# A first stage in five groups, expert weights split from step 0 on, and late fetches ahead of the stores

## What was changed

Variances come in five groups of batches, (0), (1), (2, 3), (4, 5), (6, 7), in place of four pairs. The load of the attention weights is issued after the first root, and the scaling of Wo moves later on VectorE. ScalarE copies the transposes of batches 6 and 7. In the second stage a sixth job, the second half of batch 0's values, stands ahead of the steps, where it was a job of step 1. The split of weight block 0 stands ahead of the steps and blocks 1 to 7 in steps 0 to 6; later experts' blocks keep their steps. At the end the queue fetches batches 4 to 7 first and stores all eight batches afterwards.

```diff
     SHARED = range(3, 6)
+
+    GROUPS = [(0, 1), (1, 2), (2, 4), (4, 6), (6, 8)]
+    GROUP_OF = [0, 1, 2, 2, 3, 3, 4, 4]
     SLOTS = 4
     with stack:
         x_all = sb("x_all", [P, NT, D])
...
                 act.dma_start(norm_col[:, :], norm_w).then_inc(w_in, 16)
-                act.dma_start(w_raw[:, :, :, :], w_attn).then_inc(w_in, 16)
 
                 def roots(g):
-                    r = slice(g * 2 * TPB, (g + 1) * 2 * TPB)
+                    r = slice(GROUPS[g][0] * TPB, GROUPS[g][1] * TPB)
                     act.wait_ge(var_done, g + 1)
                     act.activation(rstd[:, r], var[:, r], ACT.Abs_reciprocal_sqrt).then_inc(root, 1)
 
                 def scaled(b):
                     s = b % SLOTS
-                    act.wait_ge(nw, 10 * (b // 2 + 1))
+                    act.wait_ge(nw, 10 * (GROUP_OF[b] + 1))
                     if b >= SLOTS:
                         act.wait_ge(xn_stored[s], 16 * (b // SLOTS))
                         act.wait_ge(t_done[b % 2], (b - SLOTS) // 2 + 1)
...
                         act.activation(xt_at[b][:, HI, :, :], t_ps[b % 2][:, :, :], ACT.Copy).then_inc(kept_hi, 1)
 
                 roots(0)
+                act.dma_start(w_raw[:, :, :, :], w_attn).then_inc(wa_in, 16)
+                roots(1)
                 scaled(0)
-                roots(1)
                 scaled(1)
+                roots(2)
                 keep(0)
+                keep(1)
                 scaled(2)
-                roots(2)
+                roots(3)
                 scaled(3)
-                keep(1)
-                roots(3)
-                act.wait_ge(w_in, 64)
-                act.activation(attn_w[:, HI, :, :, :], w_raw[:, 0:3, :, :], ACT.Copy).then_inc(w_hi, 1)
                 scaled(4)
                 keep(2)
+                roots(4)
+                act.wait_ge(wa_in, 16)
+                act.activation(attn_w[:, HI, :, :, :], w_raw[:, 0:3, :, :], ACT.Copy).then_inc(w_hi, 1)
                 scaled(5)
                 keep(3)
                 scaled(6)
                 scaled(7)
+                keep(6)
+                keep(7)
 
             @block.vector
             def _(dve):
...
                        .then_inc(lt_read[s], 1)
 
-                for g in range(3):
-                    measure(2 * g)
-                    measure(2 * g + 1)
+                for g in range(4):
+                    for b in range(*GROUPS[g]):
+                        measure(b)
                     variances(g)
-                    if g == 1:
-                        dve.wait_ge(w_in, 64)
-                        for k in range(KD):
-                            dve.tensor_scalar(w_raw[:, 3, k, :], w_raw[:, 3, k, :], norm_col[:, k:k + 1], None,
-                                              ALU.mult).then_inc(wo_scaled, 1)
                 scaled(3)
                 by_feature(0)
+                scaled(4)
                 measure(6)
                 measure(7)
-                variances(3)
-                scaled(4)
+                variances(4)
                 by_token(0)
                 by_feature(1)
                 scaled(5)
                 by_token(1)
                 by_feature(2)
+                dve.wait_ge(w_in, 48)
+                dve.wait_ge(wa_in, 16)
+                for k in range(KD):
+                    dve.tensor_scalar(w_raw[:, 3, k, :], w_raw[:, 3, k, :], norm_col[:, k:k + 1], None,
+                                      ALU.mult).then_inc(wo_scaled, 1)
                 dve.wait_ge(wo_scaled, KD)
-                dve.tensor_copy(wo_r[:, HI, :, :], w_raw[:, 3, :, :]).then_inc(w_hi, 1)
+                dve.tensor_copy(wo_r[:, HI, :, :], w_raw[:, 3, :, :]).then_inc(wo_hi, 1)
                 by_token(2)
                 by_feature(3)
                 for b in range(4, B):
-                    keep_turned(dve, b)
-                    dve.tensor_copy(turned[b % TURNED].rearrange("p (k n) -> p k n", k=KD), t_ps[b % 2][:, :, :])\
-                       .then_inc(t_read[b % 2], 1)
+                    if b < 6:
+                        keep_turned(dve, b)
+                        dve.tensor_copy(turned[b % TURNED].rearrange("p (k n) -> p k n", k=KD), t_ps[b % 2][:, :, :])\
+                           .then_inc(t_read[b % 2], 1)
                     by_token(b - 1)
                     by_feature(b)
                 by_token(B - 1)
...
 
 
-    FIRST = [("k", 0, 0), ("k", 0, 1), ("q", 0, 0), ("q", 0, 1), ("v", 0, 0)]
+    FIRST = [("k", 0, 0), ("k", 0, 1), ("q", 0, 0), ("q", 0, 1), ("v", 0, 0), ("v", 0, 1)]
     AFTER_GATE = {0: ("kt", 0, 0), 1: ("v", 0, 1), 2: ("u", 0, 0), 3: ("x", 0, 0), 4: ("kt", 0, 1),
                   6: ("x", 0, 1), 7: ("u", 0, 1), 8: ("kt", 0, 2), 9: ("k", 1, 0), 10: ("k", 1, 1),
                   11: ("q", 1, 0), 12: ("q", 1, 1), 13: ("u", 0, 2), 14: ("x", 0, 2), 15: ("x", 0, 3)}
     AFTER_DOWN = {1: ("y", -1, 3), 5: ("y", 0, 0), 9: ("y", 0, 1), 13: ("y", 0, 2), 14: ("v", 1, 0)}
-    SPECIAL = {("gate", 3): None, ("down", 0): ("top", 0, 0), ("gate", 5): ("x", 0, 0)}
+    SPECIAL = {("gate", 1): None, ("gate", 3): None, ("down", 0): ("top", 0, 0), ("gate", 5): ("x", 0, 0)}
 
     def job_of(place, u):
         if (place, u) in SPECIAL:
...
 
-            m = u % SB - 2
+            m = u % SB - 2 if u >= SB else u + 1
             n = u // SB * MI + m
             return n if 0 <= m < MI and n < E * MI else None
...
                             sp.dma_start(zero_rows[:, n * TPB * D:(n + 1) * TPB * D],
                                          y_sb[:, :, :].rearrange("p t d -> p (t d)")).then_inc(zeroed, 16)
+                    if u == 0:
+                        load_weights(2)
                     if u >= 1 and block_of(u - 1) is not None and block_of(u - 1) + 2 < E * MI:
...
                         fetch_f(u - TS - 3)
                     if u % 2 == 0 and (u + 4) // 2 < 2 * NT:
                         load_lb((u + 4) // 2)
-                for n in range(F_EARLY):
-                    store_out(n)
                 sp.wait_ge(dn_done, XS)
                 for n in range(F_EARLY, B):
                     sp.wait_ge(last_out[n - F_EARLY], 16)
                     fetch_f(n)
-                for n in range(F_EARLY, B):
+                for n in range(B):
                     store_out(n)
                 sp.wait_ge(o_out, 16 * B)
...
                 mask(0)
                 gates_log(1)
+                low(0)
                 for u in range(LAST):
                     n = u - AHEAD
...
                 sums_turned(0)
                 gates_left(0)
+                gates_exp(1)
                 evacuate(FIRST[4])
-                gates_exp(1)
                 gates_ln(1)
+                evacuate(FIRST[5])
                 decays(0)
+                weights(0)
                 for u in range(LAST):
                     n = u - AHEAD
```

More of the change, by code:

```diff
@@ L159, in normalise @@
         x_in = [sem(f"x_in{b}") for b in range(B)]
-        w_in, consts, setup = sem("w_in"), sem("consts"), sem("setup")
-        w_hi, w_lo, wo_scaled = sem("w_hi"), sem("w_lo"), sem("wo_scaled")
+        w_in, wa_in, consts, setup = sem("w_in"), sem("wa_in"), sem("consts"), sem("setup")
+        w_hi, wo_hi, w_lo, wo_scaled = sem("w_hi"), sem("wo_hi"), sem("w_lo"), sem("wo_scaled")
         st, aggr, var_done, root, nw = sem("st"), sem("aggr"), sem("var_done"), sem("root"), sem("nw")
@@ L247, in finish_root @@
                     pool.tensor_scalar(shift[:, r], shift[:, r], -1.0, None, ALU.mult).then_inc(nw, 1)
+                pool.memset(f32(q_st[0]), 0.0).then_inc(setup, 1)
                 finish_root(0)
-                pool.memset(f32(q_st[0]), 0.0).then_inc(setup, 1)
                 finish_root(1)
                 pool.memset(f32(q_st[1]), 0.0).then_inc(setup, 1)
-                finish_root(2)
-                finish_root(3)
+                for g in range(2, len(GROUPS)):
+                    finish_root(g)
                 for b in range(KEPT):
@@ L262, in _ @@
                                        ALU.subtract).then_inc(w_lo, 1)
-                pool.wait_ge(w_hi, 2)
+                pool.wait_ge(wo_hi, 1)
                 pool.tensor_tensor(wo_r[:, LO, :, :], w_raw[:, 3, :, :], f32(wo_r[:, HI, :, :]),
@@ L325, in variances @@
                 def variances(g):
-                    first, last = g * 2 * TPB, (g + 1) * 2 * TPB
+                    first, last = GROUPS[g][0] * TPB, GROUPS[g][1] * TPB
                     dve.wait_ge(st, last)
@@ L335, in scaled @@
                     s = b % SLOTS
-                    dve.wait_ge(nw, 10 * (b // 2 + 1))
+                    dve.wait_ge(nw, 10 * (GROUP_OF[b] + 1))
                     if b >= SLOTS:
@@ L429, in _ @@
                 turn(1)
-                pe.wait_ge(w_in, 64)
+                pe.wait_ge(w_in, 48)
                 for b in range(B):
@@ L1478, in _ @@
                 make(FIRST[4])
+                make(FIRST[5])
                 for u in range(LAST):
```

## The computation

```python
xn = _layernorm(x)                       # x: (8, 512, 256)
# attention: 16 heads of 16, chunks of 128 tokens, a state carried from chunk to chunk
q = silu(xn @ Wq.T); k = silu(xn @ Wk.T); v = xn @ Wv.T
lf = cumsum of log_sigmoid(xn @ Wf.T + delta) inside each chunk
o  = (q * exp(lf)) @ S + (tril(q @ k.T) * exp(lf_i - lf_j)) @ v
S  = exp(tot) * S + (k * exp(tot - lf)).T @ v
s  = (rms_norm(o) * norm_weight) @ Wo.T
# experts: each takes its 128 best tokens of each batch
affinity = softmax(xn @ gate_w.T);  gating, idx = top_k(affinity.T, 128)
h  = silu(x_in @ w_gate.T) * (x_in @ w_up.T)          # x_in = xn[idx], 1024 hidden
out.at[idx].add(gating * (h @ w_down.T))
return x + s * silu(out)
```

## The kernel as it stood

| what | value |
|---|---|
| median of 3 runs | 893.77 us (892.22 to 895.04) |
| profiled execution, its own time | 893.34 us |
| span of the profiled execution | 891.6 us |
| TensorE busy | 800.4 us, 90% of the span |
| VectorE / ScalarE / GpSimd busy | 566.5 / 498.7 / 429.0 us |
| granted TensorE clock, mean | 0.952 of full speed |
| chain that ended last, by engine | PE 64%, DVE 8%, POOL 7%, ACT 5%, DMA 5%, issue 5% |

### Its profile

How to read it: one execution, slowest core, us unless ns; L and a number is a source line. 1 busy time by engine, 2 the same in 40 slices (tenths; PEclk the granted TensorE clock), 3 DMA queues, 4 the chain that set the end, 5 groups by cost and what they waited for, 6 DMA issues and landing times.

```text
span 891.6 us, 15824 instructions
## 1 busy us (share of the span) xinstructions
PE 800.4 (90%) x5648; PEld 682.0 (76%) x5648; DVE 566.5 (64%) x1027; ACT 498.7 (56%) x1165; POOL 429.0 (48%) x383
## 2 busy tenths in 40 slices
PE   1665799999999999999999999999999999999930
PEld 1443578888888888888888888888888888888830
DVE  5685455657855775557665766568656766556575
ACT  4654755566546664665556645665566545654431
POOL 5647641656245642566255815563357525470230
PEclk9965699999999999999999999999999999999975
DMA  8756796658667775678576766676667767663947
GB/s 284 283 166 157 206 343 221 159 152 186 194 157 159 188 195 143 150 183 202 154 160 181 156 219 142 164 187 193 157 140 193 195 157 210 162 134 117 277 106 221
DMA packets 132847, 163.89 MB, mean 184 GB/s; under 512 B 11808, under 2 KB 102432, under 8 KB 132640
## 3 DMA queue, kind: packets, MB, share of 16 engines
q1 hardware_dynamic: 119904, 145.00, 55.6%
q0 software_dynamic: 12288, 16.79, 12.1%
q10 hardware_dynamic: 576, 1.09, 0.3%
HBM read 117.48 MB, written 45.35 MB: 183 GB/s over the span
## 4 chain that ended last, share of the span: by engine, by line
PE 64%; DVE 8%; POOL 7%; ACT 5%; issue 5%; DMA 5%; SPq 1%; another core or an unknown queue 1%; DVEq 0%; ACTq 0%; POOLq 0%
PE g_ps L1408 16%; PE y_ps L1434 15%; PE up_ps L1408 15%; PE a_ps L1374 3%; PE o_ps L1398 3%; DMA qk_dram<-qk_r 3%; PE m_ps L1326 3%; PE m_ps L1356 2%; POOL w_r L803 2%; PE m_ps L1334 2%; POOL ffn_dram L833 2%; PE m_ps L1351 1%; POOL xg L821 1%; DMA w_raw<-w_experts 1%; ACT dec_both L971 1%
## 5 line engine op out<-in xcount | busy, mean ns | idle before, releaser
L1434 PE MATMUL y_ps<-w_r,hid_r 128*128 128x256 f32 x1536 | 205.5, 283 | 1.6 <-DVE hid_r L1292 1.6
L1408 PE MATMUL up_ps<-xgt,w_r 128*128 128x512 f32 x768 | 203.8, 400 | 0.0
L1408 PE MATMUL g_ps<-xgt,w_r 128*128 128x512 f32 x768 | 201.6, 398 | 1.0 <-DVE sg L1278 1.0
L1434 PEld LDWEIGHTS y_ps<-w_r,hid_r 128*128 128x128 f32 x1536 | 192.9, 190 | 3.1 <-DVE hid_r L1292 2.3
L1278 DVE SCALAR_TENSOR_TENSOR sg<-sg,g_ps 128x512 f32<-128x512 f32 x128 | 87.6, 685 | 169.2 <-ACT sg L1062 162.5
L803 POOL TENSOR_TENSOR w_r<-w_raw,w_r 128x768 fp32r<-128x768 f32 x64 | 122.3, 1912 | 101.5 <-ACT w_r L991 101.2
L1408 PEld LDWEIGHTS up_ps<-xgt,w_r 128*128 128x128 f32 x768 | 138.2, 188 | 25.9
L1408 PEld LDWEIGHTS g_ps<-xgt,w_r 128*128 128x128 f32 x768 | 135.5, 189 | 24.2 <-DVE sg L1278 0.8
L1062 ACT ACTIVATE sg<-g_ps 128x512 f32<-128x512 f32 x128 | 76.4, 597 | 125.7 <-PE g_ps L1408 121.7
L833 POOL DMA_INDIRECT ffn_dram<-y_sb,idx_all x64 | 105.0, 1640 | 74.7 <-DVE y_sb L1206 58.9
L798 POOL TENSOR_SCALAR_AFFINE_SELECT lb_row<-lb_row 128x1024 f32<-128x1024 f32 x64 | 78.2, 1232 | 95.5 <-DMA lb_row<-lb_tiles 95.4
(11 more groups left out here) (234 smaller groups left out, 950.5 us busy)
## 6 DMA issues: line engine op xcount, KB each, us to landing
lb_row<-lb_tiles SPq DMA_DIRECT2D x64, 512.0 KB, 4.5
w_raw<-w_experts SPq DMA_DIRECT2D x64, 384.0 KB
qk_dram<-qk_r SPq DMA_DIRECT2D x32, 512.0 KB, 4.4
k_st<-qk_dram SPq DMA_DIRECT2D x96, 128.0 KB, 3.3
arena<-qk_dram SPq DMA_DIRECT2D x192, 64.0 KB, 3.4
x_all<-x SPq DMA_DIRECT2D x8, 512.0 KB, 10.3
xn_dram<-xn SPq DMA_DIRECT2D x8, 512.0 KB, 5.5
e_row<-lb_tiles SPq DMA_DIRECT2D x64, 64.0 KB
```

Of the source, the lines that this page charges most:

```text
L1408: mm = pe.matmul(bank[:, :], w_r[:, m, a, at:at + P], xgt[:, b, k, half * 512:(half + 1) * 512], start=(j == 0 and k == 0), stop=(j == len ...
L1434: mm = pe.matmul(y_ps[:, j, :], hid_r[p][:, a, j * P:(j + 1) * P], w_r[:, m, b, DOWN:DOWN + D], start=(m == 0 and q == 0 and j % 2 == 0), ...
```

## Timing with the edit

Change in run time: -0.42%.

The changed kernel takes 889.64 us (median of 8 runs, 889.18 to 891.28), the kernel before 894.19 us in the 8 runs beside it. The ratio is 0.9958, with a 95% interval of 0.9948 to 0.9967: faster by 4.5 us by the medians and 3.8 by the ratio, about a third of the 12 that were forecast, and outside the stated range of 876 to 887. The profiled execution took 889.70 us, with a span of 888.0.

A forecast was written before the change was run, and what follows sets the result against it. TensorE was taken to set the pace from step 8 of the second stage to the end of the expert work, with the tail behind it. 893.8 - 2.5 - 3.5 - 5.5 = 882.3, say 882 us; range 876 to 887.

The forecast's parts named there:

- the tail: End of the kernel: fetches of batches 4 to 7 issued earlier close a 7.12 us gap, crowded stores return 1.6; 5.5 us net.
- the first stage: Start of the kernel: first variances no longer wait for the second batch, x loads get through earlier; 2.5 us gain.
- the weight splits: Second stage, early steps: earlier splits of the first eight blocks, with the value job out of step 1, gain 3.5 us.
- the long middle: Step 8 to end of expert work: TensorE busy 642.04 of 645 us, so its end moves as much as its start.
- The way to a slower kernel: Steps 0 to 6 and end: early weight blocks make ScalarE and GpSimd wait, held-back stores end last; some 897 us, chance 0.04.

## Looking back

### Why the prediction was wrong

The kernel became 4.5 us faster by the medians (889.64 against 894.19 us; ratio 0.9958, interval 0.9948 to 0.9967) where 12 us were forecast. The main cause of the measured gain is the tail: with only the late fetches put ahead of the stores, and nothing else of the change, the kernel took 888.15 us (893.73 for the kernel before beside it), no slower than with all of it. The two terms for the start, 2.5 us for the first stage and 3.5 us for the weight splits, were the steps that failed: neither brought anything. The term for the tail was sized too high, 5.5 us for a measured 4.3.

Some words for what follows. A gate product is the first product of an expert block on TensorE, from step 8 of the second stage on; the last down product ends the expert work. The queue is SP's list of DMAs, which it issues in order.

**That the long middle passes on what its start gains.** The prediction took TensorE to set the pace from step 8 to the end of the expert work. From the seventh gate product on this held. TensorE is busy for 637.81 of 640 us from 210 to 850 us, and against the kernel before the seventh gate product and the last down product both came later, by 0.68 and 0.67 us. Ahead of the seventh it did not always hold: in the profile of one experiment, which moved a load forward in the queue, the fourth gate product came 4.49 us sooner and the seventh and the last down product only 2.51.

**The first stage, 2.5 us forecast.** The prediction had the stage start and so end sooner, because the first variances no longer wait for the second batch. This failed; the second stage began at 43.71 us in place of 43.62. The part that was argued did happen: the first scaling began at 10.77 us in place of 14.41, 3.6 us sooner. What was missed stands in the diff. VectorE's list now had the scaling of batch 4 ahead of the statistics of batches 6 and 7, and it runs in order: it stood 4.45 us for batch 4's shift, and the last two batches were measured at 25.42 us in place of 22.32. The gain of the first batch was lost on the last, and the last one ends the stage. With that one order put back the second stage began at 41.28 us, 2.4 us sooner than in the changed kernel, the last down product came 3.6 us sooner and the kernel took 886.41 us. The prediction read only the first batch, and priced the end of the stage by it.

**The weight splits, 3.5 us forecast.** This failed. The prediction counted a wait of 3.37 us on ScalarE as gain, though it said itself that two buffers pace the loads. The wait moved: the longest grew to 4.38 us, at 110.92 us, the total between 85 and 130 us hardly changed (7.3 us in place of 7.6), and the first gate product came 1.8 us later. With the splits put back into steps 2 to 9 the kernel took 888.58 us, about 1 us less than the changed kernel, with more waiting of ScalarE for weights (10.2 us). What the traces show in place of the gain is a longer wait in the queue. It holds each weight load until GpSimd has made the low half that frees the raw buffer, and keys, queries and decay rows stand behind it: between 85 and 116 us it stood 10.3 us for GpSimd in place of 5.5, and one load of decay rows went out at 104.71 us in place of 101.08. With the splits put back it stood 5.8 us, and the first gate product came 4.25 us sooner; but the fourth came only 1.2 us sooner.

Which wait sets the pace stayed open. With a third raw buffer ScalarE waited no more for weights, and the last down product came only 0.1 us sooner: ScalarE then stood until 110.04 us for decay rows, and the queue still stood 9.2 us for GpSimd. Moving the decay rows' load ahead in the queue as well brought the last down product 2.5 us forward in one profile, but no difference in the times that their spread lets one see. Moving 4 MB of stores of zeros four steps later brought nothing (889.07 us). The other part of this term, the value job taken out of step 1, was not tested alone.

**The tail, 5.5 us forecast.** The prediction had the late fetches, issued ahead of four stores, close a gap of 7.12 us before batch 4's combination, and the crowded stores give back 1.6 us. The mechanism was right and one size was off. The gap closed in full: from the start of the last down product to the end of the last combination it takes 26.12 us in place of 33.34. What comes back was put at 1.6 us, without a working, and measured 3.0: the span ends 6.3 us after the last combination in place of 3.3. The stores of the early batches now wait behind the fetches until 872.56 us, though the first was ready at 861.83, and all eight are due together. From 875 to 887 us the DMA engines are full (busy share 1.08, 381 GB/s; before, 0.60 and 199 GB/s from 877 us on), so the transfers end the kernel and no longer VectorE. Net 4.3 us in the profiles of the two kernels.

**The way to a slower kernel.** The prediction gave 0.04 to a slower kernel, some 897 us, by waits inside steps 0 to 6 and stores that end last. Both showed in part, at some 1.8 us at the first gate product and 3.0 us at the end, in place of enough to make the kernel slower.

### What to carry to other kernels

A stage that ends with its last batch gains nothing from an earlier first batch if a later item of an in-order list is held back for it: read the whole new list for a wait that now stands ahead of work that was ready. A wait for a load is not the price of moving that load; look at what the same engine waits for next, and at what the queue holds back while it waits to issue the load. Here the term that was a gap on the last chain, the 7.12 us, closed in full, while two terms from the middle of a pipeline brought nothing; it is one case. And when work ahead of a set of stores is made faster, count their bytes too: held back, they end the kernel at the rate of the transfers.

### What the runs showed of the hardware

A small VectorE copy that began just after a GpSimd operation was held until that operation ended. The low half of weight block 0 now stands beside the end of the top-k search; in the changed kernel's timeline, and in that of the kernel before:

```profile
75.07 1.80 POOL L810 TENSOR_TENSOR w_r<-w_raw,w_r 128x768 fp32r<-128x768 f32 x1
75.12 1.83 DVE L1280 COPY top_rev<-dec_more 64x128 f32<-64x128 f32 x1
```

```profile
74.89 0.21 DVE L1270 COPY top_rev<-dec_more 64x128 f32<-64x128 f32 x1
...
75.91 1.09 POOL L798 TENSOR_SCALAR_AFFINE_SELECT lb_row<-lb_row 128x1024 f32<-128x1024 f32 x1
75.96 1.12 DVE L1272 COPY top_rev<-dec_more 64x128 f32<-64x128 f32 x1
```

The copy of 64x128 took 1.83 us in place of 0.21 and ended with GpSimd's operation (at 76.95 and 76.87 us). In the kernel before, the same happened to a second copy of this shape: 1.12 us, beside an operation of 1.09 us that had begun 0.05 us earlier. The first transpose of the top-k results began at 78.65 us in place of 77.59. The Trainium skill, page "SBUF — State Buffer", section "Terms", says that VectorE and GpSimd arbitrate for one pair of SBUF ports, which is held for the whole instruction, and that the loser blocks and does not share. The trace agrees: the copy takes 1.83 us beside an operation of 1.80, where half its pace would be 0.42.
